# Turning the experts' rows with VectorE's block transposes instead of TensorE's

### What is the reference?

```python
xs = x.reshape(-1, x.shape[-1])                 # 4096 x 256
topw, sel = jax.lax.top_k(xs @ gate_w, 2)
topw = jax.nn.softmax(topw, axis=-1)
comb = (jax.nn.one_hot(sel, E) * topw[..., None]).sum(axis=1)
out = jnp.zeros_like(xs)
for i in range(8):
    h = jax.nn.silu(xs @ w1[i]) * (xs @ w3[i])  # 4096 x 1024
    out = out + comb[:, i:i + 1] * (h @ w2[i])
```

### What does the change do?

The rows come in by five transfers in place of one. Four bring 64 columns each to a group of 32 partitions, so that row 32j + c lies on partition c of its group, at place j; a fifth brings the four numbers behind the values to a tile `xm` of their own. VectorE's block transpose, which turns each 32 x 32 block in place, then writes the SBUF tile `xt`, with the values on partitions; ScalarE and VectorE read it where they read `XB`. This puts the values on partitions in another order than before, so `tail_3` writes them permuted and the gate's weights are loaded permuted. TensorE's transposes and `XB` are gone. `x_turn` stands after the fourth piece in VectorE's order, and for the first tile at its very start, ahead of the first split of weights.

```diff
@@ -452,7 +452,10 @@
             for w, at in (("l_wq", 0), ("l_wk", D), ("l_wv", NQK)):
                 v = dram[w].rearrange("(a p) n -> p a n", p=P)
                 sp.dma_start(W[1][:, :, at:at + v.shape[2]], v).then_inc(wts_in, 16)
-            sp.dma_start(gate[:, :, :], dram["gate_w"].rearrange("(a p) n -> p a n", p=P)).then_inc(wts_in, 16)
+            g = dram["gate_w"].rearrange("(a i r) n -> i a r n", a=DH, r=32)
+            for i in range(P // 32):
+                row = 32 * DH * (i % 2)
+                sp.dma_start(gate[row:row + 32 * DH, i // 2, :], g[i]).then_inc(wts_in, 16)
             for l, w in enumerate(("g_wo", "l_wo")):
                 v = dram[w].rearrange("(m two h d) n -> h two d m n", two=2, h=HPG, d=HD)
@@ -994,7 +997,7 @@
             v.tensor_copy(downT[:, 1, :], PR[1][0:LAT, 0:P]).then_inc(setup_v, 1)
             layer_norm_h(0)
             dve.wait_ge(nw_in, 32)
-            dve.wait_ge(wts_in, 16 * 5)
+            dve.wait_ge(wts_in, 16 * (4 + P // 32))
             dve.wait_ge(setup_pe, 2 * DH)
             for a in range(DH):
                 v.tensor_scalar(W[0][:, a, 0:D], W[0][:, a, 0:D], normw[:, 0, a:a + 1], None, ALU.mult)
@@ -1086,8 +1089,9 @@
             def tail_3(b):
                 dve.wait_ge(rstd2_ready, 2 * b + 2)
                 for t in range(TT):
-                    last = v.tensor_scalar(Ff[:, b % 2, t, 0:D], Xres[:, t, :], mv2[:, t, 0:1], rr2[:, t:t + 1],
-                                           ALU.subtract, ALU.mult)
+                    last = v.tensor_scalar(Ff[:, b % 2, t, 0:D].rearrange("p (i a r) -> p a i r", a=DH, r=32),
+                                           Xres[:, t, :].rearrange("p (a i r) -> p a i r", a=DH, r=32),
+                                           mv2[:, t, 0:1], rr2[:, t:t + 1], ALU.subtract, ALU.mult)
                 last.then_inc(f_ready, 1)
             def tail_4(b):
@@ -1215,7 +1219,9 @@
         hi1, lo1 = sb("hi1", [P, DH, F], F32R), sb("lo1", [P, DH, F], F32R)
         hi3, lo3 = sb("hi3", [P, DH, F], F32R), sb("lo3", [P, DH, F], F32R)
         hi2, lo2 = sb("hi2", [P, FC, D], F32R), sb("lo2", [P, FC, D], F32R)
-        xg = sb("xg", [P, UNROLL, MT // P, XW])
+        xg = sb("xg", [P, UNROLL, MT // 32, 32 * DH])
+        xm = sb("xm", [P, UNROLL, MT // P, XW - D])
+        xt = sb("xt", [P, DH * MT])
         second_f = sb("second_f", [P, MT // P])
         wsel = sb("wsel", [P, UNROLL, MT // P])
         dest_u = sb("dest_u", [P, UNROLL, MT // P], U32)
@@ -1226,18 +1232,17 @@
         ys = sb("ysb", [P, UNROLL, MT // P, D])
         HB = [pb(f"HB{n}", [P, 2 * MT]) for n in range(RING)]
-        XB = pb("XB", [P, DH * MT])
         YB = [pb(f"YB{n}", [P, MT // P, D]) for n in range(UNROLL)]
         x_in = [sem(f"xg_in{n}") for n in range(UNROLL)]
         y_out = [sem(f"y_out{n}") for n in range(UNROLL)]
         raw_in = A["raw_in"]
-        x_psum, x_hi, x_lo = sem("x_psum"), sem("x_hi"), sem("x_lo")
+        x_turned, x_hi, x_lo = sem("x_turned"), sem("x_hi"), sem("x_lo")
         w_hi, w_lo = sem("w_hi"), sem("w_lo")
         h_psum, silu_done, gated, h_hi, h_lo = (sem("h_psum"), sem("silu_done"), sem("gated"), sem("h_hi"), sem("h_lo"))
         dest_v, dest_ready, x1_in = sem("dest_v"), sem("dest_ready"), A["x1_in"]
         l2_done, y_read = sem("l2_done"), sem("y_read")
-        STORE = 16 * MT // P
+        STORE, ROWS_IN = 16 * MT // P, 16 * (P // 32 + 1)
         passed_g, passed = sem("epassed_g"), sem("epassed")
@@ -1292,12 +1297,17 @@
             def load_x(j, r, s):
                 if not (isinstance(r, int) and r == 0):
-                    sp.wait_ge(x_psum, j - UNROLL + 1)
+                    sp.wait_ge(x_turned, j - UNROLL + 1)
                     sp.wait_ge(dest_ready, j - UNROLL + 1)
                 sp.sem_inc(passed, 1)
                 at = sp.value_load(row_i[0:1, bass.ds(j, 1)], min_val=0, max_val=ROWS - MT)
-                sp.dma_start(xg[:, s, :, :], dram["xs"][bass.ds(at, MT), :].rearrange("(m p) n -> p m n", p=P)
-                             ).then_inc(x_in[s], 16)
+                rows = dram["xs"][bass.ds(at, MT), :]
+
+                for i in range(P // 32):
+                    sp.dma_start(xg[32 * i:32 * i + 32, s, :, :],
+                                 rows[:, 32 * DH * i:32 * DH * (i + 1)].rearrange("(j c) n -> c j n", c=32)
+                                 ).then_inc(x_in[s], 16)
+                sp.dma_start(xm[:, s, :, :], rows[:, D:XW].rearrange("(m p) n -> p m n", p=P)).then_inc(x_in[s], 16)
             sp.wait_ge(A["scattered"], 16 * 2 * TT * B)
             load_x(0, 0, 0)
@@ -1313,7 +1323,7 @@
             j, r = tiles(sp, tile)
             for s in range(2):
-                sp.wait_ge(x_in[s], 16 * (r + 2))
+                sp.wait_ge(x_in[s], ROWS_IN * (r + 2))
             for q in range(NQ):
                 sp.wait_ge(raw_in[q], 48 * (j + 3))
             sp.sem_inc(passed, 1)
@@ -1342,16 +1352,6 @@
         @block.tensor
         def _(pe):
             mm = nc.tensor.matmul
-
-            def turn_x(j, r, s):
-                pe.wait_ge(x_in[s], 16 * (r + 1))
-                if not (isinstance(j, int) and j == 0):
-                    pe.wait_ge(x_lo, j)
-                for m in range(MT // P):
-                    for a in range(DH):
-                        last = nc.tensor.transpose(XB[:, a * MT + m * P:a * MT + (m + 1) * P],
-                                                   xg[:, s, m, a * P:(a + 1) * P], ident)
-                last.then_inc(x_psum, 1)
             def first(j, s, f):
@@ -1381,8 +1381,6 @@
                                   stop=(f == FC - 1 and m == MT // P - 1 and p == 2))
                 last.then_inc(l2_done, 1)
-            turn_x(0, 0, 0)
-
             def tile(j, r, s):
                 for f in range(FC):
                     first(j, s, f)
@@ -1392,9 +1390,6 @@
                         second(j, s, f - LP)
                     elif not (isinstance(j, int) and j == 0):
                         second(j - 1, (s - 1) % UNROLL, FC - LP + f)
-                    if f == 4:
-                        nxt = (s + 1) % UNROLL
-                        turn_x(j + 1, r if nxt else r + 1, nxt)
             j, _ = tiles(pe, tile)
             for f in range(FC - LP, FC):
@@ -1428,8 +1423,8 @@
                     where_fresh(act, j, high, otherwise)
             def x_high(j, s):
-                act.wait_ge(x_psum, j + 1)
-                nc.scalar.activation(hx[:, s, :, :], XB[:, :].rearrange("p (a n) -> p a n", a=DH), ACT.Copy
+                act.wait_ge(x_turned, j + 1)
+                nc.scalar.activation(hx[:, s, :, :].rearrange("p a (j c) -> p a j c", c=32), xt[:, :].rearrange("p (j a c) -> p a j c", a=DH, c=32), ACT.Copy
                                      ).then_inc(x_hi, 1)
             def evacuate(j, r, s):
@@ -1483,25 +1478,32 @@
                 else:
                     where_fresh(dve, j, low, otherwise)
+            def x_turn(j, r, s):
+                dve.wait_ge(x_in[s], ROWS_IN * (r + 1))
+                if not (isinstance(j, int) and j == 0):
+                    dve.wait_ge(x_lo, j)
+                v.transpose(xt[:, :], xg[:, s, :, :].rearrange("p j n -> p (j n)")).then_inc(x_turned, 1)
+
             def x_low(j, s):
                 dve.wait_ge(x_hi, j + 1)
-                v.tensor_tensor(lx[:, s, :, :], XB[:, :].rearrange("p (a n) -> p a n", a=DH),
-                                hx[:, s, :, :].bitcast(F32), ALU.subtract).then_inc(x_lo, 1)
+                v.tensor_tensor(lx[:, s, :, :].rearrange("p a (j c) -> p a j c", c=32), xt[:, :].rearrange("p (j a c) -> p a j c", a=DH, c=32),
+                                hx[:, s, :, :].bitcast(F32).rearrange("p a (j c) -> p a j c", c=32), ALU.subtract).then_inc(x_lo, 1)
             def places(j, r, s):
-                dve.wait_ge(x_in[s], 16 * (r + 1))
+                dve.wait_ge(x_in[s], ROWS_IN * (r + 1))
                 if not (isinstance(r, int) and r == 0):
                     dve.wait_ge(y_out[s], STORE * r)
                 steps = Steps(dve, dest_v, 3, j)
                 own = own_f[:, bass.ds(j, 1), :].rearrange("p one m -> p (one m)")
-                steps.did(v.tensor_tensor(second_f[:, :], own, xg[:, s, :, SECOND], ALU.is_equal))
+                steps.did(v.tensor_tensor(second_f[:, :], own, xm[:, s, :, SECOND - D], ALU.is_equal))
                 steps.settle()
-                steps.did(v.tensor_tensor(second_f[:, :], second_f[:, :], xg[:, s, :, WGT + 1], ALU.mult))
+                steps.did(v.tensor_tensor(second_f[:, :], second_f[:, :], xm[:, s, :, WGT + 1 - D], ALU.mult))
                 steps.settle()
-                steps.did(v.tensor_tensor(wsel[:, s, :], second_f[:, :], xg[:, s, :, WGT], ALU.add))
-                v.tensor_copy(dest_u[:, s, :], xg[:, s, :, TOKEN]).then_inc(dest_ready, 1)
-
+                steps.did(v.tensor_tensor(wsel[:, s, :], second_f[:, :], xm[:, s, :, WGT - D], ALU.add))
```

(5 more changed lines are left out.)

### Where does the old version spend its time?

The page is one execution under the profiler, slowest core; times in us unless marked ns, Lnnn a source line. Parts: engine busy times, 40 slices in busy tenths (PEclk is TensorE's granted clock), DMA queues, the critical chain, the costliest instruction groups (busy, mean ns, idle before and its releaser), DMA issues. The chain is left out here.

```text
span 1334.9 us, 30068 instructions
## 1 busy us (share of the span) xinstructions
PE 1147.7 (86%) x9450; PEld 966.8 (72%) x9451; DVE 862.4 (65%) x2462; ACT 602.9 (45%) x1195; POOL 244.0 (18%) x219
## 2 busy tenths in 40 slices
PE   3799999898989997773299999999999999999960
PEld 2455566565656565553299999999999999999950
DVE  4655566776767677554466766757586767667537
ACT  4467775766666665431222423323232424233225
POOL 4111111122121313223201111111111111111110
PEclk9799999998999998885599999999999999999985
DMA  3587668788786868836813324151424242241216
GB/s 105 142 200 181 157 161 188 174 192 202 170 211 160 217 154 210 228 115 241 279 40 85 71 39 127 32 127 29 116 33 102 55 99 61 32 127 33 34 19 250
DMA packets 106230, 173.35 MB, mean 130 GB/s; under 512 B 9968, under 2 KB 74224, under 8 KB 102000
## 3 DMA queue, kind: packets, MB, share of 16 engines
q1 hardware_dynamic: 91504, 149.73, 42.9%
q0 software_dynamic: 13440, 17.97, 8.1%
q10 hardware_dynamic: 1152, 4.19, 0.8%
HBM read 112.69 MB, written 59.16 MB: 129 GB/s over the span
## 5 line engine op out<-in xcount | busy, mean ns | idle before, releaser
L1369 PE MATMUL HB<-hx,hi 128*128 128x256 f32 x1152 | 326.4, 283 | 2.3 <-DVE lx L1488 2.3
L1369 PE MATMUL HB<-lx,hi 128*128 128x256 f32 x1152 | 322.6, 280 | 0.0
L1369 PE MATMUL HB<-hx,lo 128*128 128x256 f32 x1152 | 322.6, 280 | 0.0
L839 ACT ACTIVATE probs<-SC 128x1024 f32<-128x1024 f32 (+2 forms) x288 | 252.1, 904 | 145.9 <-PE SC L625 87.4
L1457 ACT ACTIVATE gate_s<-HB 128x256 f32<-128x256 f32 x288 | 107.9, 382 | 347.3 <-PE HB L1369 340.5
L1519 DVE TENSOR_TENSOR prod<-gate_s,HB 128x256 f32<-128x256 f32 x288 | 120.8, 420 | 155.9 <-ACT gate_s L1457 110.5
L1369 PEld LDWEIGHTS HB<-hx,hi 128*128 128x128 f32 x1152 | 219.2, 190 | 2.7 <-DVE lo L1474 2.7
L1369 PEld LDWEIGHTS HB<-lx,hi 128*128 128x128 f32 x1152 | 217.8, 189 | 0.0
L1369 PEld LDWEIGHTS HB<-hx,lo 128*128 128x128 f32 x1152 | 217.5, 189 | 0.0
L1331 POOL DMA_INDIRECT ys<-ysb,dest_u x72 | 113.5, 1577 | 535.2 <-ACT ysb L1441 508.5
L1379 PE MATMUL YB<-hi,hh 128*128 128x256 f32 x576 | 162.3, 282 | 3.6 <-DVE lh L1523 3.1
(11 more groups left out here) (157 smaller groups left out, 1633.4 us busy)
## 6 DMA issues: line engine op xcount, KB each, us to landing
QS<-q_stack SPq DMA_DIRECT2D x64, 512.0 KB, 10.4
KS<-k_stack SPq DMA_DIRECT2D x64, 384.0 KB, 8.5
raw<-in_w SPq DMA_DIRECT2D x96, 256.0 KB, 3.3
q_stack<-hl_q SPq DMA_DIRECT2D x64, 256.0 KB
xg<-xs SPq DMA_DIRECT2D x38, 260.0 KB, 3.0
k_stack<-hl_k SPq DMA_DIRECT2D x32, 256.0 KB
ys<-pads SPq DMA_DIRECT2D x1, 4352.0 KB, 15.6
Hs<-in_x SPq DMA_DIRECT2D x8, 512.0 KB, 9.0
```

Of the source, the lines that this page charges most:

```text
L839: return nc.scalar.activation(spread(probs[:, 0, at:at + 1], dst), spread(SC[c % 2][:, 512 * bank:512 * bank + 1], src), ACT.Exp, scale=SCALE)
L1369: last = mm(out, w[:, a, c], x[:, s, a, :], start=(a == 0 and p == 0), stop=(a == DH - 1 and p == 2))
```

### What were the times without the change?

| What | Value |
|---|---|
| time, median of three runs | 1329.32 us |
| the profiled execution | 1336.67 us, of which the span is 1334.9 us |
| TensorE (PE) busy, share of the span | 1147.7 us, 86% |
| VectorE (DVE) busy | 862.4 us, 65% |
| ScalarE (ACT) busy | 602.9 us, 45% |
| experts stage, first to last transpose of `XB` | 656.6 to 1279.3 us |
| window 1100 to 1200 us | PE busy 99.56, DVE 65.50, ACT 34.13 us, granted clock 1.00, DMA share 0.34 |
| loads `xg<-xs` | 38, 260.0 KB each, median 3.0 us from issue to landing |
| queue q1 | 91504 packets, 149.73 MB, 42.9% of 16 engines' span |

### Faster or slower?

The kernel now needs 0.52% less time.

The kernel after takes 1324.76 us, the median of 20 runs, against 1331.72 us for the kernel before in 20 runs beside them; the ratio is 0.9948, with a 95% interval of 0.993 to 0.9965. That is about 7 us, or 0.5%, and the profiled execution has a span of 1324.1 us.

A forecast was written before the change was run, and what follows sets the result against it. The prediction took TensorE to bound the kernel through the experts stage. From 1329.3 us it took 16 for turns and added 1 for block transposes, 7 for the stage's start and 1 for the gate's weights: 1322 us, range 1310 to 1333.

The forecast's parts named there:

- TensorE's turn is worth 0.44 us a tile: Experts stage, TensorE: first transpose to second matmul behind takes 0.56 us, an ordinary step 0.12, so a turn costs about 0.44.
- All 36 turns would be gained, 16 us: Experts stage, TensorE: some 36 turns stand between matmuls, and removing them saves 16 us.
- The block transposes are nearly free on VectorE, 1 us in all: Experts stage: one transpose a tile, about 714 ns, mostly fits idle VectorE; TensorE loses 1 us, for tiles splitting weights too.
- The start of the stage would lose 7 us: Experts stage's start: the weight split waits for five transfers and the turn, moving the first matmul from 660.05 to about 667.
- 3 us for the small packets: First rows' load: 1280 packets replace 256; at half of 0.1 us each, 64 more packets an engine take 3 us.
- The order of VectorE's work: Start of the experts stage: VectorE has the turn first, so the split of weights waits for five transfers.
- Later loads hide: Row loads after the first tile's: issued two tiles ahead, so they hide.
- The gate's weights in four pieces would cost 1 us: Very start of the kernel: three more issues for the gate's weights cost perhaps 1 us.

### Why was the prediction right in its total and wrong in several of its terms?

The kernel after is 7 us faster because TensorE lost its turns of 0.44 us in the 27 ordinary tiles (12.1 us), while the seven tiles that bring a new expert's weights became 3.0 us longer together, and the stage starts 2.7 us later. With 1.5 us gained in the first and last tiles that makes 8.0 us for this stage in the profiled pair.

The forecast was 1322 us, 7.3 us under a kernel before of 1329.3, within 1310 to 1333. Measured was 1324.76 us, 7 us under 1331.72. The total and the verdict (within 1%) were right, and the total by luck: the stage behind its first matmul became 10.7 us shorter where 16 less 1 were forecast, and its start 2.7 us longer where 7 were, so two errors of about 4 us stood against each other.

- **TensorE's turn is worth 0.44 us a tile: right.** It was read as the time from the first of the four transposes to the second matmul behind them, 0.56 us, less one ordinary step, from one matmul's start to the next, of 0.12. Ordinary tiles then went from 17.16 to 16.72 us. The busy times of 0.27 us for each of four transposes would have promised 1.1 us a tile; they are pipelined, and only the steps of the stream count. The Trainium skill, in "TensorE: Matmul & The Clock Gate", section "Part 4: PE-mode transpose", gives some 275 ns for one 128 x 128 transpose in bf16 in a kernel's context. The rows here have 0.27 us for one float32 transpose too, but an estimate by that page's figure is 1.1 us for four, and the trace shows 0.44 between matmuls.

- **All 36 turns would be gained, 16 us: wrong, and this is why the stage gained only 10.7 us.** The step that failed is "Some 36 turns stand between matmuls: 16 us gone". It counted the turns of every tile at full value; the waits that the forecast did look for, "1 us in all for the tiles in which weights are split too", it put down to the block transposes. In the tiles where an expert's weights come in, TensorE already waited for VectorE, at a step of 0.60 to 0.66 us instead of 0.12. From the first split to the remainder `lh` that ends the wait VectorE's chain takes 8.28 us before and 8.29 after; it starts from a matmul that stood just ahead of the turn, so the turn was hidden beside it. From that matmul to the one that ends the wait it is 10.82 to 10.85 us in all seven places, with the turn in between and without it. Without the turn TensorE reached the same wait earlier: the step is 1.06 to 1.11 us. Some 9 us later, where the next turn was gone too, a further wait of some 0.3 us appeared for each new expert. The seven tiles with new weights went from 127.26 to 130.24 us together, where 0.44 us less for each would have been 124.2: 6 us lost. With the turns simply left out of the kernel before, with neither block transposes nor small packets, those tiles take 129.42 us and the wait is the same 1.07 us: 5.2 of the 6 us are lost by leaving the turns out alone. With no new weights in either kernel the stage differs by 16.65 us instead of 10.67.

- **The block transposes are nearly free on VectorE, 1 us in all: right.** They take 0.705 us each. With them left out of the kernel after, its stage is shorter by 1.2 us in all, 0.8 of it in the tiles with splits and 0.4 in the first tile.

- **The start of the stage would lose 7 us: the mechanism right, the size wrong.** It lost 2.67 us (9.01 against 6.34 us from the first load's issue to the first matmul). The forecast let the rows land 7 us behind the first issue, with 3 us for the small packets; the transpose started after 3.97 us, 1.9 us behind the issue of the fifth transfer. The term that was too large is the 3 us for the small packets. It took 0.05 us for each packet more, half of the 0.1 us of a mean one. Queue q1's busy time went from 42.9% of 16 engines over 1334.9 us to 44.9% over 1324.1, which is 350 us of one engine for 41336 packets more, or some 8 ns each; 64 more packets an engine are then some 0.5 us, an estimate. The last 1 us may be that the earlier pieces moved while SyncE still issued the later ones, where the forecast added the two; this was not tried. The loss of 2.67 us is the later start of VectorE's splits, 4.61 us behind the issue where it was 1.89. The Trainium skill, in "DMA: Bandwidth & Descriptors", section "Specifications", gives 512 B as the least transfer for line rate. The packets here are below that, at the little cost just told. The order of VectorE's work did matter as forecast: with the transpose moved behind the splits the first matmul came 8.06 us behind the issue instead of 9.01.

- **Later loads hide: right.** The four transfers of the rows and the fifth for the numbers behind them are issued two tiles ahead; ordinary tiles took the same 16.72 us in the kernel after and in the kernel before with its turns left out, which loads by one transfer.

- **The gate's weights in four pieces would cost 1 us: not seen.** Their issue takes SyncE 2.36 us instead of 0.47, but the first work on VectorE that waits for the weights starts at 19.43 us in the kernel after and at 19.54 in the kernel before. The transfers behind them are issued some 1.7 us later; whether that costs anything is lost in scatter: over seven profiled kernels the first rows' load was issued between 649.4 and 653.7 us with one transfer for the gate, and between 648.1 and 651.9 with four.

### What carries over to other kernels?

Before work is taken off the busiest engine, look whether that engine waits somewhere behind it for a chain that does not contain this work: in such stretches the removed time comes back as a longer wait. Price a removed instruction by the steps between its neighbours' starts in the stretch where it stands, once for each kind of tile, and not by its busy time or by a mean over the stage. Where a transfer is cut into pieces, count what lies behind the issue of the last piece; here the rows were there 1.9 us behind the issue of the fifth piece.

### What did the runs show that was not expected?

- The way from the matmul that frees the weights to the one that ends TensorE's wait came out at 10.82 to 10.85 us in all seven places of the kernel before, of the kernel after and of either with its turns or block transposes left out, though turns, transposes, packets and loads differ. The work in between on TensorE only sets how much of it shows as a wait: 0.60 to 0.66 us from matmul to matmul with the turn, 1.05 to 1.11 without.
- Five of the seven tiles with new weights are longer in the kernel after than with its block transposes left out, by 0.06 to 0.34 us, the first by most, 18.78 us against 18.44. In that tile VectorE's idle time marked as issue, ahead of the fourth split, is 0.72 us where it is 0.36 without the transposes, and in two others it is 0.47 and 0.49. These three tiles make up 0.65 of the transposes' 0.8 us. The split in question starts 18 us behind one block transpose and 4 us ahead of the next, so it is not the 0.7 us of a transpose's own work that delays it; what lengthens the issue was not tried.
- 1280 packets in place of 256 for the rows of a tile make up nearly all of queue q1's 41336 more, which raised its share of the span by 2 points, and no tile behind the first waited for them.
